# The last attention head in two halves of its queries

## The edit

For the last head only, the queries are handled in two halves of 256. The products of the first half with the values need blocks 0 and 1 only and go ahead of transpose 2. Transpose 3 goes ahead of the previous head's second output product. The outputs of both halves go to four banks: the first half's to the two projection banks `ps_lin`, the second half's to the two score banks `ps_s`. The fillers write `ps_t` instead of `ps_s`.

```diff
+        half_done, half_high, half_low, half_lin = (signals("att_half_" + n) for n in ("done", "high", "low", "lin"))
+        def half(h):
+            return slice(h * HALF_T, (h + 1) * HALF_T)
+        half_banks = ps_lin, ps_s
...
+                def values_of_half(u, h):
+                    pe.wait_ge(*got_low.at(u))
+                    pe.wait_ge(*spread.at(u, 2 * (h + 1)))
+                    if h == 0:
+                        pe.wait_ge(*o_high.at(u - 1))
+                        pe.wait_ge(*o_low.at(u - 1))
+                    else:
+                        pe.wait_ge(half_low, h)
+                    blocks = 2 * (h + 1)
+                    for j in range(blocks):
+                        part = slice(max(j * P, half(h).start), half(h).stop)
+                        for w, x in PARTS:
+                            mm = nc.tensor.matmul(ps_pv[:, part], values_of[w][:, u % 4, j, :], turned_parts[x][:, j, part], start=j + w + x == 0, stop=j == blocks - 1 and (w, x) == PARTS[-1])
+                    mm.then_inc(half_done, 1)
+
+                def output_of_half(u, h, c):
+                    if c == 0:
+                        pe.wait_ge(half_low, h + 1)
+                        pe.wait_ge(*wo_high.at(u))
+                        pe.wait_ge(*wo_low.at(u))
+                    for w, x in PARTS:
+                        mm = nc.tensor.matmul(half_banks[h][c][:, 0:HALF_T], wo_parts[w][:, u % 2, c * P:(c + 1) * P], o_parts[x][:, u % 2, half(h)], start=w + x == 0, stop=(w, x) == PARTS[-1])
+                    mm.then_inc(half_lin, 1)
...
                 if not first:
                     output(u - 1, 0)
-                if more:
-                    project(u + 1, 1)
+                if not more:
+                    values_of_half(u, 0)
+                    turn(u, 2)
+                    turn(u, 3)
+                    output(u - 1, 1)
+                    output_of_half(u, 0, 0)
+                    values_of_half(u, 1)
+                    output_of_half(u, 0, 1)
+                    output_of_half(u, 1, 0)
+                    output_of_half(u, 1, 1)
+                    return
...
-                if not more:
-                    values(u)
-                    output(u, 0)
-                    output(u, 1)
...
-            fill(nc, K, ps_s[0][:], 6)
+            fill(nc, K, ps_t[0][:], 6)
...
+                def out_of_half(u, h):
+                    act.wait_ge(half_done, h + 1)
+                    act.wait_ge(*o_lin.at(u - 2))
+                    nc.scalar.activation(o_parts[0][:, u % 2, half(h)], ps_pv[:, half(h)], ACT.Copy).then_inc(half_high, 1)
...
                 keep_high(u, 0)
                 keep_high(u, 1)
+                if not more:
+                    out_of_half(u, 0)
+                    keep_high(u, 2)
+                    keep_high(u, 3)
+                    out_of_half(u, 1)
+                    return
...
+                def low_of_half(u, h):
+                    dve.wait_ge(half_high, h + 1)
+                    dve.wait_ge(*o_lin.at(u - 2))
+                    nc.vector.tensor_tensor(o_parts[1][:, u % 2, half(h)], ps_pv[:, half(h)], o_parts[0][:, u % 2, half(h)].bitcast(F32), ALU.subtract).then_inc(half_low, 1)
+
+                def add_half(u, h, c):
+                    dve.wait_ge(half_lin, KC * h + c + 1)
+                    dve.wait_ge(*added.at(u - 1, c + 1))
+                    nc.vector.tensor_tensor(HID[:, c, half(h)], HID[:, c, half(h)], half_banks[h][c][:, 0:HALF_T], ALU.add).then_inc(added.sem, 1)
...
                 keep(u, 1)
                 invert(u, 3)
+                if not more:
+                    add(u - 1, (0,))
+                    low_of_half(u, 0)
+                    keep(u, 2)
+                    keep(u, 3)
+                    add(u - 1, (1,))
+                    add_half(u, 0, 0)
+                    low_of_half(u, 1)
+                    add_half(u, 0, 1)
+                    add_half(u, 1, 0)
+                    add_half(u, 1, 1)
+                    return
```

More of the change, by code:

```diff
@@ L623, in unit @@
                     output(u - 1, 0)
-                if more:
-                    project(u + 1, 1)
+                if not more:
[9 more added lines that the diff above has]
+                    return
+                project(u + 1, 1)
                 turn(u, 2)
@@ L629, in unit @@
                 turn(u, 3)
-                if more:
-                    project(u + 1, 2)
-                if not more:
-                    values(u)
-                    output(u, 0)
-                    output(u, 1)
+                project(u + 1, 2)
             for u in range(HEADS):
                 unit(u, first=u == 0, more=u + 1 < HEADS)
-            fill(nc, K, ps_s[0][:], 6)
+            fill(nc, K, ps_t[0][:], 6)
         @block.scalar
@@ L731, in unit @@
                     take(u + 1, 2)
-                if not more:
-                    out(u)
             split(0)
@@ L836, in low, with add @@
                     nc.vector.tensor_tensor(o_parts[1][:, u % 2, :], ps_pv[:], o_parts[0][:, u % 2, :].bitcast(F32), ALU.subtract).then_inc(o_low.sem, 1)
-                def add(u):
-                    for c in range(KC):
+                def add(u, which=range(KC)):
+                    for c in which:
                         dve.wait_ge(*o_lin.at(u, c + 1))
@@ L860, in unit @@
                 keep(u, 3)
-                if not more:
-                    low(u)
-                    add(u)
             for u in range(HEADS):
```

## The program it belongs to

```python
q = jnp.einsum('bsh,dh->bsd', x, q_w).reshape(b, s, NH, QHD)[..., :NOPE]
kv = jnp.einsum('bsh,dh->bsd', x, kv_w)
k = kv[..., :NH * NOPE].reshape(b, s, NH, NOPE)
v = kv[..., NH * NOPE:NH * (NOPE + VD)].reshape(b, s, NH, VD)
scores = jnp.einsum('bqnd,bknd->bnqk', q, k) * scale
scores = jnp.where(causal, scores, -1000000000.0)
p = jax.nn.softmax(scores, axis=-1)
attn = jnp.einsum('bnqk,bknd->bqnd', p, v).reshape(b, s, NH * VD)
attn_out = jnp.einsum('bsd,hd->bsh', attn, o_w)
hid = hidden_states + attn_out
```

## Baseline

| | before |
|---|---|
| median of 3 runs | 909.28 us (908.51 to 911.39) |
| the profiled execution's own time | 909.97 us |
| its span, slowest of 8 cores (core 1) | 908.2 us (903.7 to 908.2) |
| TensorE / VectorE / ScalarE / GpSimd busy | 838.1 / 617.8 / 589.4 / 500.0 us |
| mean granted TensorE clock | 0.981 to 0.986 of full |

### Its profile

How to read it: one execution, slowest core, us unless ns; L and a number is a source line. 1 busy time by engine, 2 the same in 40 slices (tenths; PEclk the granted TensorE clock), 3 DMA queues, 4 the chain that set the end, 5 groups by cost and what they waited for, 6 DMA issues and landing times. The chain is left out here.

```text
span 908.2 us, 16151 instructions; the slowest of 8 cores (903.7 to 908.2 us)
## 1 busy us (share of the span) xinstructions
PE 838.1 (92%) x4988; PEld 692.1 (76%) x4988; DVE 617.8 (68%) x1311; ACT 589.4 (65%) x1342; POOL 500.0 (55%) x642
## 2 busy tenths in 40 slices
PE   7968999999879999996899999999999999999997
PEld 4336888888657788755788888888898888988776
DVE  4544566566544998678788797887978879765431
ACT  4955676676535666485676868768687686863542
POOL 0113445555314866226877786777877868776300
PEclk9999999999989999998999999999999999999999
DMA  7020664111032422043111012020021201000000
GB/s 232 0 64 14 175 186 145 47 48 47 1 84 49 80 71 58 11 136 104 54 23 55 1 24 67 24 66 2 25 66 25 65 2 35 1 13 1 1 1 12
DMA packets 20419, 48.04 MB, mean 53 GB/s; under 512 B 4688, under 2 KB 8272, under 8 KB 19440
## 3 DMA queue, kind: packets, MB, share of 16 engines
q1 hardware_dynamic: 20336, 47.02, 19.3%
HBM read 46.68 MB, written 0.33 MB: 52 GB/s over the span
## 5 line engine op out<-in xcount | busy, mean ns | idle before, releaser
L2177 POOL TENSOR_TENSOR dl_sides<-dl_sides,dl_dec 128x512 f32<-128x512 f32 x112 | 140.4, 1254 | 73.0 <-PE dl_k L1600 72.9
L1600 PE MATMUL dl_k<-dl_sides 128*128 128x128 f32 (+1 forms) x896 | 111.4, 277 | 2.2 <-POOL dl_sides L2177 1.2
L1600 PEld LDWEIGHTS dl_k<-dl_sides 128*128 128x128 f32 x896 | 107.9, 194 | 4.4 <-POOL dl_sides L2177 1.4
L783 POOL TENSOR_TENSOR att_prob<-att_prob,att_inv 128x128 f32<-128x128 f32 (+1 forms) x64 | 44.7, 720 | 84.3 <-DVE att_inv L814 84.3
L1564 PE MATMUL dl_a<-XN_part,dl_w_part 128*128 128x512 f32 (+2 forms) x360 | 79.3, 357 | 10.5 <-DVE dl_yq L1979 8.6
L1872 ACT ACTIVATE dl_z<-dl_t 64x128 f32<-64x128 f32 x192 | 52.1, 271 | 33.3 <-PE dl_t L1626 29.7
L2058 DVE TENSOR_TENSOR dl_tm<-dl_tm,dl_t 128x256 f32<-128x256 f32 x112 | 46.6, 416 | 36.3 <-PE dl_t L1635 35.0
L1564 PEld LDWEIGHTS dl_a<-XN_part,dl_w_part 128*128 128x128 f32 x360 | 55.7, 191 | 20.3 <-DVE dl_yq L1979 10.2
L1152 POOL TENSOR_TENSOR moe_up_part<-moe_up,moe_up_part 128x512 fp32r<-128x512 f32 x25 | 35.9, 1436 | 57.7 <-ACT moe_up_part L1093 57.7
L1626 PEld LDWEIGHTS dl_t<-dl_tm,dl_mt 128*128 128x128 f32 x384 | 47.8, 190 | 15.9 <-issue 10.8
L1626 PE MATMUL dl_t<-dl_tm,dl_mt 128*128 128x128 f32 x384 | 53.2, 280 | 4.7 <-ACT dl_ts L1859 4.0
(11 more groups left out here) (350 smaller groups left out, 2305.4 us busy)
## 6 DMA issues: line engine op xcount, KB each, us to landing
dw_proj<-in_delta_w SPq DMA_DIRECT2D x8, 1152.0 KB, 7.2
att_w<-in_attn_w SPq DMA_DIRECT2D x16, 512.0 KB, 4.6
moe_up<-in_ff_up SPq DMA_DIRECT2D x5, 1024.0 KB, 8.2
dl_beta<-beta_rows SPq DMA_DIRECT2D x16, 256.0 KB, 4.7
moe_down<-in_ff_down SPq DMA_DIRECT2D x5, 512.0 KB, 9.2
dw_out<-in_delta_w SPq DMA_DIRECT2D x8, 256.0 KB, 7.2
moe_share<-route_rows SPq DMA_DIRECT2D x8, 256.0 KB, 4.2
moe_up<-in_ff_up SPq DMA_DIRECT2D x1, 1280.0 KB, 9.3
```

The costliest lines, as they stand in the source:

```text
L783: nc.gpsimd.tensor_tensor(part, part, inv[:, u % 2, i:i + 1].broadcast_to([P, (i + 1) * P]), ALU.mult).then_inc(normed.sem, 1)
L1600: mm = nc.tensor.matmul(bank_k[b][:, c * CH:c * CH + reads * HALF], ks[p][:, at], second, start=True, stop=True)
L2177: nc.gpsimd.tensor_tensor(both, both, bcast(d.rearrange("p n two -> p two n"), 3, half), ALU.mult).then_inc(b_kd.sem, 1)
```

## Expected

The prediction took a chain in the attention stage's last 13 us as the bound, with TensorE's progress through its own list deciding. Gains of 0.85, 3.0 and 0.3 us summed to 4.15, giving 905.1 us, range 903.3 to 907.6.

## Measured

Run time stayed within half a per cent, down by 0.46%.

| | before | after |
|---|---|---|
| median, first comparison | 909.12 us | 905.03 us |
| ratio, 95% interval | | 0.9954 (0.9940 to 0.9967) |
| ratio in a second comparison, on another chip | | 0.9942 (0.9927 to 0.9956) |
| span of the profiled execution, slowest core | 908.2 us | 902.8 us |
| mean granted TensorE clock by core | 0.981 to 0.986 | 0.983 to 0.988 |

What follows compares the result with a forecast made beforehand.

Steps and rivals of the forecast that it cites:

- The sum: Whole program: 0.85 us ahead of the tail, 3.0 in the tail and 0.3 in the fillers make 4.15 us, to 905.1 us.
- The last block's transpose (transpose 3) goes ahead of the previous head's second output product: Last head, ahead of the tail: transpose 3 starts earlier, so the last low copy ends at about 249.1 instead of 249.98: 0.85 us.
- The tail from the last copy to the fillers: End of attention: from the last low copy's end to the fillers' start, 6.70 us becomes about 3.7, saving 3.0 us.
- narrow products: Tail of attention: twelve narrower products with the values take about 1.8 us, before 2.11.
- half copies: Tail of attention: two half copies of the result, with hand-overs, take about 1.0 us.
- two half outputs: Tail of attention: two half outputs of about 0.45 us each, on separate banks with no wait for a sum between them.
- The first half's values: Last head: six products fit between the second block's low copy and transpose 2, delaying that transpose by some 0.35 us.
- weight loads set the narrow products' pace: Tail of attention: at the pace of the six products, weight loads bound the twelve narrower ones, about 1.8 us.
- The fillers end last and set the next stage's start: Attention's end: six fillers end at 259.26 us, after VectorE's last sum; the next stage's first TensorE work comes 1.60 us later.
- The fillers shorter by 0.3 us on average: Attention's end: six fillers, 2.58 us near half clock, may shorten with fewer idle stretches, some 0.3 us on average.
- half clock may take 0.7 back: Tail of attention: the narrow products may meet a half-clock stretch like that from 246 to 248 us, which costs 0.7 us.
- It should arrive whole: Behind the attention stage: nothing downstream waits for a fixed time, so all 4.15 us should reach the program's time.

## Review

### Why the prediction was right in the total and wrong in a part of its steps

The main cause of the gain is work and waits taken off the chain at the end of the attention. At full clock the stretch from the last head's transpose 0 (the transpose of its first block) to the next stage's first filler went from 15.85 to 13.15 us, 2.70 us. The slowest core gained 4.1 us, the mean core 4.3 to 5.0 in the two comparisons. Beside the 2.70 us that is some 0.3 us in the next stage's start, 1.1 to 1.6 us of half clock less over the whole span, and about 0.3 us that is not assigned. Below, "span times clock" is a core's span times its mean granted clock, the time that it would need at full clock if TensorE were always the limit.

- **The sum: 4.15 us, to 905.1.** Measured 4.1 us, to 905.03. That it was met so closely is luck: two of its three terms were of the wrong size and offset each other.
- **The last block's transpose (transpose 3) goes ahead of the previous head's second output product: 0.85 us.** This step failed. It was read from a core at half clock, where the output product ahead of the transpose took 1.63 us. At full clock it took 0.94, and transpose 3 had to wait for GpSimd's division nearly as long. With the order changed alone, the kernel took 1.0011 of the time before (0.9987 to 1.0035), and the last head's values started 6.62 us after transpose 0 instead of 6.64. The core that it was read from did gain there, because it was at half clock both times: the last low copy ended 6.98 us after transpose 0 instead of 7.90, 0.92 us.
- **The tail from the last copy to the fillers: 6.70 to 3.7, 3.0 us.** On the same core it measured 3.20 us (6.70 to 3.50), at full clock 2.71 (6.16 to 3.45). The parts came near their prices: narrow products 1.63 us start to start (said 1.8), half copies 0.90 (said 1.0), two half outputs 0.82 (said 0.9). The first half's values, ahead of this stretch, delayed transpose 2 by 0.18 us (said 0.35). That weight loads set the narrow products' pace was not tested; on a core at full clock their twelve loads took 1.49 us beside the products' 1.60. Of the full-clock 2.71 us, the separate bank alone is worth 1.05: with only the second output product in a bank of its own, the tail went from 15.85 to 14.79 us (the program to 0.9963 of its time, 0.9946 to 0.9980, which has some clock in it). The halves make the rest: 0.51 in the values, 0.48 in the copies, and 0.67 in the outputs by subtraction. From the other side, with the halves kept but one output bank for each half the tail was 13.90 us: 1.95 us for the halves and 0.75 for the second banks.
- **The fillers end last and set the next stage's start.** Right: with them removed from the changed kernel the tail was 0.95 us shorter, and the mean core's span 1.0 us. But the slowest core's time did not follow (0.9943 of the time before, against 0.9942 with them), and part was given back before the first expert product: 0.7 us on a core whose next stage began at half clock (0.51), 0.3 us on the mean core.
- **The fillers shorter by 0.3 us on average; half clock may take 0.7 back.** Mis-sized. On the slowest core of the profile before they went from 2.58 to 1.55 us; at full clock they stayed (1.53 and 1.55). In the two profiled executions half clock cost four of eight cores 2.9 us of tail before, and two of eight cores 0.5 us after: 1.3 us less on average, not 0.3. The counts of cores are of one execution each; over all runs the clock's loss fell by 1.1 to 1.6 us.
- **It should arrive whole.** The work does: span times clock fell by 3.35 us on one chip, against 2.70 in the tail and 0.28 in the next stage. The clock is a matter of its own. The old kernel with fillers in TensorE's waits had full clock through this stage on all eight cores, and took 0.9996 of the time before (0.9976 to 1.0015); the mean core gained 0.9 us. Half clock in the 40 us from the next stage's first filler, which cost the mean core 2.4 us in the profiled execution before, was still there (2.6), and in the changed kernel too (2.4).

The Trainium skill, in TensorE: Matmul & The Clock Gate, section "What's actually happening", says that the engine's clock is gated by how busy the engine has been, with 1.2 GHz and 2.4 GHz as its two levels. The windows here agree on the levels (0.50 and 1.00 of full). That activity matters in this stage is not shown here: with the waits filled no core of eight had half clock in the tail, against four before, but neither had any with one bank more and TensorE's waits of 1.98, 1.46 and 1.41 us left as they were.

### What to carry to other kernels

Price a change to a latency chain from a core and a stretch at full clock, and look at all cores before doing so: one core's gap can be the clock's and not the program's. At a stage's end, where no other work fills the waits, a spare output bank for the last product costs nothing and was the best single edit here (1.05 us of the tail). A repair of the clock in one stage has to be judged by the whole program, and on many executions, since half clock can stand in the next stage as well and meets other cores each time.

### What the runs showed of the hardware that was not expected

- Eight cores that run one program (the kernel before) fell into two groups in one execution: tails of 15.85 and of 18.7 us, with nothing between, according to whether half clock met the stretch. TensorE's waits were the same up to the first half-clock stretch on core 1 and core 3 (1.98 us of wait ahead of transpose 2 on both).
- In all kernels with the halved last head whose start of the next stage was read (the changed one, the one with one bank for each half, the one without end fillers), ScalarE begins that stage at the same moment as TensorE (core 0: 254.92 and 254.94 us); in the kernel before it begins 0.25 us after it (core 1: 261.12 and 260.87), and also with the bank alone changed (core 0: 257.08 and 256.83). On cores with full clock in that start the first expert product then comes 7.58 instead of 7.86 us after the first filler. Why ScalarE leaves the barrier earlier was not tried.
- The kernel with one bank for each half, 0.75 us longer in its tail, lost 2 us less to the clock than the changed kernel, and was as fast. In the profiled executions the difference stands in the 40 us from the next stage's first filler: no half clock on any of its eight cores, against 2.4 us lost by the mean core of the changed kernel. The cause stays open.
